# The attention loop of a fused transformer kernel in another order, with another opening

## The diff under test

The loads come in the order x of the first batch, context, Wk, Wq, x of two more batches, Wv, Wo, and the rest of x last. TensorE starts with the keys; v's product runs in four pieces of two batches between the first batches' query, scores and turns, and ScalarE instead of VectorE copies it out. Its copy lies in the space of the second expert's w2. The first norm's statistics are kept for all tiles and made in sets of one, one, one, three and two batches.

In the loop the router's turn and the router itself work on batch r-2 instead of r-1, positions and scatter on r-3 instead of r-2, so that there are B + 3 bodies. Each engine's steps are put in another order. The softmax's steps on VectorE are split (largest, less_max, sums, inverse), the slot is made by other small operations, and which rows were kept is found once after the loop.

```diff
+K_BANK = ((3, 7), (6, 3))
+V_BANK = (7, 6, 3, 7)
+SETS = ((0, 1), (1, 2), (2, 3), (3, 6), (6, B))
-        v0s, = carve(probT[0:TC].rearrange("p c s -> p (c s)"), [(HB, NH, B, DH)])
+        v0s, = carve(wbuf[0:TC, 3 * DK * F:], [(HB, NH, B, DH)])
...
         @block.tensor
             def body(r):
                 if n.valid:
                     scores(n, 0)
+                if p3.valid:
+                    positions(p3)
...
                 if n2.valid:
                     turn_in(n2)
+                if pp.valid:
+                    turn_router(pp)
                 if n.valid:
                     scores(n, 1)
                 if b.valid:
                     turn(b, 1, 0)
                     turn(b, 1, 1)
-                if r.shift(-2).valid:
-                    positions(r.shift(-2))
...
+                if pp.valid:
+                    router(pp)
+                if b.valid:
+                    turn(b, 1, 2)
                 if n2.valid:
                     proj(n2)
                 if b.valid:
-                    turn(b, 1, 2)
-                if p.valid:
-                    turn_router(p)
-                if b.valid:
                     attend(b)
-                if p.valid:
-                    router(p)
 
-            v0()
-            k0(0)
+            pe.wait_ge(ld["ctxT"], 16)
+            pe.wait_ge(ld["w0k"], 16)
+            k0(0, 0)
+            k0(1, 0)
             pe.wait_ge(consts.sem, CONSTS)
-            pe.wait_ge(eV, B)
             turn_in(first)
-            k0(1)
-            pe.wait_ge(ld["w0qo"], 32)
+            k0(0, 1)
+            pe.wait_ge(ld["w0q"], 16)
             proj(first)
+            scores(first, 0)
+            pe.wait_ge(ek0.sem, 1)
+            k0(1, 1)
+            pe.wait_ge(ld["w0v"], 16)
+            pe.wait_ge(ek0.sem, 2)
+            v0(0)
             turn_in(second)
+            pe.wait_ge(ek0.sem, 3)
+            v0(1)
+            scores(first, 1)
+            proj(second)
             pe.wait_ge(ek0.sem, 4)
-            scores(first, 0)
-            proj(second)
-            scores(first, 1)
+            v0(2)
+            pe.wait_ge(eV, 2)
+            v0(3)
...
         @block.vector
             def body(r):
+                if b.valid:
+                    inverse(b, 1)
+                if n.valid:
+                    largest(n, 0)
+                if p3.valid:
+                    place(p3, True)
                 if n.valid:
                     less_max(n, 0)
-                if pp.valid:
-                    choose(pp)
+                if p3.valid:
+                    place(p3, False)
                 if p.valid:
                     residual1(p)
                     norm2(p)
+                if r.n < 2:
+                    norm1(3 + r.n)
                 if n.valid:
                     sums(n, 0)
+                    largest(n, 1)
+                    inverse(n, 0)
                     less_max(n, 1)
                 if pp.valid:
-                    place(pp, True)
-                    place(pp, False)
-                if r.shift(3).valid:
-                    norm1(r.shift(3))
+                    choose(pp)
                 if n.valid:
                     sums(n, 1)
...
         @block.scalar
             def body(r):
-                if p.valid:
-                    copy_attended(p)
...
+                if pp.valid:
+                    copy_router(pp)
                 if b.valid:
                     copy_probs(b, 1, 0)
                     copy_probs(b, 1, 1)
+                if n3.valid:
+                    norm1(n3)
+                if b.valid:
+                    copy_probs(b, 1, 2)
+                if n2.valid:
+                    copy_proj(n2)
+                if n.valid:
+                    probs(n, 1)
+                if pp.valid:
+                    gate(pp)
+                if b.valid:
+                    copy_attended(b)
                 if p.valid:
                     norm2(p)
...
         @block.gpsimd
             def body(r):
                 if r.shift(2).valid:
                     keys(r.shift(2))
+                if r.n == 0:
+                    gp.wait_ge(vld, 16)
+                    values(r)
+                if r.shift(1).valid:
+                    values(r.shift(1))
+                if r.shift(-3).valid:
+                    scatter(r.shift(-3))
+                if r.n < 2:
+                    scales1(3 + r.n)
+                if r.shift(1).valid:
+                    normalise(r.shift(1), 0)
                 if r.shift(-1).valid:
                     scales_of(r.shift(-1), ln2, rs2, ap2, mv2, vare2, rstd2, nmean2, nmr2)
                 if r.shift(1).valid:
-                    values(r.shift(1))
-                    normalise(r.shift(1), 0)
-                if r.shift(-2).valid:
-                    scatter(r.shift(-2))
-                if r.shift(3).valid:
-                    scales1(r.shift(3))
-                if r.shift(1).valid:
                     normalise(r.shift(1), 1)
```

More of the change, by code:

```diff
@@ L200, in build @@
         rstd = sb("rstd", [P, 2])
+        st1 = sb("st1", [P, NT, 6])
+        mv1 = sb("mv1", [P, NT, 2])
+        vare1 = sb("vare1", [P, NT])
+        nmean1 = sb("nmean1", [P, NT])
+        nmr1 = sb("nmr1", [P, NT])
+        rstd1 = sb("rstd1", [P, NT])
         st2 = sb("st2", [P, 2, 6])
@@ L227, in build @@
         lm = sb("lm", [P, 2, E])
-        pos = sb("pos", [P, 2])
-        slot = sb("slot", [P, NT])
+        pos = sb("pos", [P, NT])
+        slot = sb("slot", [P, 2])
+        over = sb("over", [P, 2])
+        capc = sb("capc", [P, 2])
+        farc = sb("farc", [P, 2])
         keep = sb("keep", [P, NT])
-        skip = sb("skip", [P, 2])
         grec = sb("grec", [P, NT])
@@ L296, in build @@
         tan = stage("gates_tanh", 1)
-        ln1, rs1, ap1 = stage("ln1_statistics", 4), stage("ln1_rstd", 4), stage("ln1", 2)
+        ln1, rs1, ap1 = sem("ln1_statistics"), sem("ln1_rstd"), stage("ln1", 2)
         kb, vb = stage("keys_block_diagonal", 1), stage("values_block_diagonal", 1)
@@ L384, in _ @@
             xv = a["x"].rearrange("(t p) d -> p t d", p=P)
+            sp.dma_start(x[:, 0:2, :], xv[:, 0:2, :]).then_inc(ld["x0"], 16)
             sp.dma_start(ctxT[:], a["ctxT"]).then_inc(ld["ctxT"], 16)
+            sp.dma_start(w0[:, 1], a["w0"][:, 1]).then_inc(ld["w0k"], 16)
+            sp.dma_start(w0[:, 0], a["w0"][:, 0]).then_inc(ld["w0q"], 16)
+            sp.dma_start(x[:, 2:6, :], xv[:, 2:6, :]).then_inc(ld["x1"], 16)
             sp.dma_start(w0[:, 2], a["w0"][:, 2]).then_inc(ld["w0v"], 16)
[L387 to L390, removed]
+            sp.dma_start(w0[:, 3], a["w0"][:, 3]).then_inc(ld["w0o"], 16)
             for dst, src in ((wg[:], a["wg"]), (gates4[:], a["gates"].partition_broadcast(P)), (clips[:], a["clips"].partition_broadcast(P))):
                 sp.dma_start(dst, src).then_inc(ld["small"], 16)
-            sp.dma_start(x[:, 4:NT, :], xv[:, 4:NT, :]).then_inc(ld["x1"], 16)
+            sp.dma_start(x[:, 6:NT, :], xv[:, 6:NT, :]).then_inc(ld["x2"], 16)
             sp.dma_start(b1[:], a["b1"]).then_inc(ld["b1"], 16)
@@ L475, in _ @@
             const(gp.memset(zeroc[:], 0.0))
+            const(gp.memset(capc[:], float(CAP)))
+            const(gp.memset(farc[:], 2.0 * SLOTS))
             const(gp.memset(magicc[:], MAGIC))
@@ L548, in scatter, with scales1 @@
                                           oob_is_err=False).then_inc(scat[r.parity][t], 16)
[L550 to L554, removed]
+            mhalf_n, epsc_n, zeroc_n = (m[:, 0:1] for m in (mhalf, epsc, zeroc))
+            def scales1(i):
+                lo, hi = (2 * b for b in SETS[i])
+                at, shape = slice(lo, hi), [P, hi - lo]
+                gp.wait_ge(ln1, 2 * hi)
+                gp.tensor_tensor(nmean1[:, at], zeroc_n.broadcast_to(shape), mv1[:, at, 0], ALU.subtract).then_inc(rs1, 1)
+                gp.tensor_tensor(vare1[:, at], mv1[:, at, 1], epsc_n.broadcast_to(shape), ALU.add).then_inc(rs1, 1)
+                gp.wait_ge(rs1, 4 * i + 2)
+                gp.tensor_tensor(rstd1[:, at], vare1[:, at], mhalf_n.broadcast_to(shape), ALU.pow).then_inc(rs1, 1)
+                gp.wait_ge(rs1, 4 * i + 3)
+                gp.tensor_tensor(nmr1[:, at], nmean1[:, at], rstd1[:, at], ALU.mult).then_inc(rs1, 1)
+            first = Round(0, 0, B)
+            scales1(0)
+            gp.wait_ge(ek0.sem, 2)
+            keys(first)
+            scales1(1)
+            gp.wait_ge(ek0.sem, 4)
+            keys(Round(0, 1, B))
+            scales1(2)
             gp.wait_ge(vpad, 16)
             gp.memset(zerosid, NOBODY).then_inc(idset, 1)
[L557 to L564, removed]
+            normalise(first, 0)
+            normalise(first, 1)
             def body(r):
@@ L571, in body @@
                 if r.shift(1).valid:
-                    values(r.shift(1))
-                    normalise(r.shift(1), 0)
-                if r.shift(-2).valid:
-                    scatter(r.shift(-2))
```

(133 more changed lines are left out.)

15 lines of the change are left out of this document (7 added, 8 removed).

## The computation

```python
x = x + tanh(g_xattn[0]) * L0_xattn(layernorm(x), ctx)      # softmax(Q K^T / 4) V, then Wo
x = x + tanh(g_ffn[0])   * L0_ffn(layernorm(x), ...)        # 8 experts, top 1, capacity 256
x = x + tanh(g_xattn[1]) * L1_xattn(layernorm(x), ctx, ctx) # correlation by FFT, 5 best delays
x = x + tanh(g_ffn[1])   * L1_ffn(layernorm(x), ...)        # gated, fake-quantised

def L0_ffn(x):                                              # the part before the experts
    logits = x @ wg
    idx = argmax(softmax(logits));  mask = one_hot(idx, 8)
    position = cumsum(mask, axis=0) - 1;  mask = mask * (position < 256)
    dispatched = rows of x by (expert, position);  ...
```

## The kernel as it stood

| what | before |
|---|---|
| median of three runs | 488.89 us (488.36 to 489.2) |
| the profiled execution's own time | 489.45 us |
| span of its trace | 487.5 us |
| granted TensorE clock, mean of the span | 0.925 |
| TensorE busy | 410.9 us, 84% |
| VectorE busy | 269.7 us, 55% |
| ScalarE busy | 203.7 us, 42% |
| GpSimd busy | 213.7 us, 44% |

### One profiled run, no edit

The page is one execution under the profiler, slowest core; times in us unless marked ns, Lnnn a source line. Parts: engine busy times, 40 slices in busy tenths (PEclk is TensorE's granted clock), DMA queues, the critical chain, the costliest instruction groups (busy, mean ns, idle before and its releaser), DMA issues.

```text
span 487.5 us, 6505 instructions
## 1 busy us (share of the span) xinstructions
PE 410.9 (84%) x2128; PEld 309.4 (63%) x2128; DVE 269.7 (55%) x567; ACT 203.7 (42%) x373; POOL 213.7 (44%) x327
## 2 busy tenths in 40 slices
PE   4867997798887758999999999989996999398275
PEld 3646786676675534888888888657764788133132
DVE  1367778977975243543011100258768687459885
ACT  0434655755744421522222221354422345697561
POOL 4228656767646222121111111146775675264153
PEclk9987999999997885999999999989998999699697
DMA  8499800000000002555664520230000000000013
GB/s 270 139 338 388 295 2 14 9 24 23 1 22 25 21 19 77 163 190 186 226 226 153 187 94 31 83 121 1 1 1 1 0 0 1 0 2 1 0 65 108
DMA packets 20105, 42.72 MB, mean 88 GB/s; under 512 B 2359, under 2 KB 14482, under 8 KB 17900
## 3 DMA queue, kind: packets, MB, share of 16 engines
q1 hardware_dynamic: 18188, 37.06, 22.8%
q0 software_dynamic: 1888, 5.30, 3.1%
HBM read 31.56 MB, written 11.14 MB: 88 GB/s over the span
## 4 chain that ended last, share of the span: by engine, by line
PE 52%; DVE 19%; issue 12%; POOL 10%; ACT 5%; DMA 1%; POOLq 0%; DVEq 0%; SPq 0%; ACTq 0%
PE ps L686 40%; PE ps L762 3%; PE ps L725 3%; POOL wbuf L621 3%; POOL rstd L511 2%; PE ps L788 2%; DVE pool L1419 2%; DVE den L1428 2%; DVE mx L1413 2%; DVE mx L1414 1%; DVE wbuf L1644 1%; DVE wbuf L1783 1%; DVE pool L1422 1%; DVE hmaxs L1739 1%; DMA w0b<-in_w 1%
## 5 line engine op out<-in xcount | busy, mean ns | idle before, releaser
L686 PE MATMUL ps<-dspT,wbuf 128*128 128x256 f32 x256 | 57.9, 385 | 0.0
L686 PE MATMUL ps<-wbuf,pool 128*128 128x256 f32 x256 | 56.4, 379 | 0.0
L1263 ACT ACTIVATE pool<-ps,b 128x256 f32<-128x256 f32 x64 | 26.7, 470 | 70.5 <-PE ps L686 70.5
L1173 ACT ACTIVATE xn<-x,nmr,rstd 128x256 f32<-128x256 f32 (+1 forms) x64 | 35.0, 594 | 45.7 <-POOL nmr L513 44.1
L686 PEld LDWEIGHTS ps<-dspT,wbuf 128*128 128x128 f32 x256 | 49.0, 194 | 6.9 <-issue 0.3
L686 PEld LDWEIGHTS ps<-wbuf,pool 128*128 128x128 f32 x256 | 48.6, 190 | 6.6
L1587 DVE TENSOR_TENSOR pool<-ps,b 128x512 f32<-128x512 f32 x8 | 5.5, 692 | 84.8 <-PE ps L686 84.8
L596 POOL DMA_INDIRECT expert_rows_by_token<-pool,eids x16 | 15.7, 980 | 83.1 <-DVE pool L1587 80.7
L534 POOL TENSOR_TENSOR pool<-pool,rden 128x1232 f32<-128x1232 f32 x16 | 36.0, 2251 | 11.4 <-DVE rden L1432 11.3
L506 POOL TENSOR_TENSOR nmean<-zeroc,mv 128x2 f32<-128x2 f32 x32 | 7.0, 220 | 76.9 <-DVE mv L1400 76.9
L1155 ACT COPY pool<-ps 104x512 f32<-104x512 f32 x48 | 26.5, 585 | 23.4 <-PE ps L788 23.4
(11 more groups left out here) (217 smaller groups left out, 842.4 us busy)
## 6 DMA issues: line engine op xcount, KB each, us to landing
wbuf<-in_w SPq DMA_DIRECT2D x16, 1024.0 KB, 5.0
dispatched<-pool SPq DMA_DIRECT2D x4, 514.0 KB, 9.8
dsp<-dispatched SPq DMA_DIRECT2D x8, 257.0 KB, 5.7
expert_rows_by_token<-pool SPq DMA_DIRECT2D x4, 512.0 KB, 13.6
pool<-expert_rows_by_token SPq DMA_DIRECT2D x8, 256.0 KB, 4.5
out<-x SPq DMA_DIRECT2D x8, 256.0 KB, 2.1
x<-in_x SPq DMA_DIRECT2D x1, 1536.0 KB, 8.7
w0b<-in_w SPq DMA_DIRECT2D x4, 256.0 KB, 6.6
```

The source lines that it names most:

```text
L686: return pe.matmul(o, l, r, start=(k == 0), stop=(k == n - 1))
L1173: act.activation(dst(t), x[:, r.n * 2 + t, :], ACT.Identity, bias=nr[:, t:t + 1], scale=rr[:, t:t + 1]).then_inc(ap.sem, 1)
L1263: act.activation(hid[:, r.parity, f], ps[:, 2 + f // 2, (f % 2) * CAP:(f % 2 + 1) * CAP], ACT.Gelu_apprx_tanh, bias=b1[:, bass.ds(r.n * FK ...
```

## Forecast, written ahead of the run

It took TensorE's work to bound the opening, and TensorE's wait for VectorE's lm to hold up the loop. 488.9 - 7 (opening) - 7 (loop) + 2 (tail) = 477 us, range 469 to 485.

## On the chip

The kernel now needs 4.0% less time.

The changed kernel is faster: 0.9602 of the time before, 95% interval 0.9555 to 0.9648, which is 469.4 us against 488.85. Of its four runs two took 468.05 and 470.62 us at a mean granted TensorE clock of 0.936 and 0.919, and two took 477.51 and 479.33 at 0.906; the ratio is that of the first two, while the median of all four is 474.06. The forecast was 477 (469 to 485).

The account below looks back on a forecast made before the run.

Parts of the forecast that it names:

- The loop's term: In the loop: TensorE's 9.0 us wait for VectorE's lm goes, rounds fall from 17.28 to near 16.0; about 7 us won.
- The opening's term: Ahead of the loop: v's product moves behind the first scores, so the loop opens at about 31; 7 us won.
- The drain's term: In the tail: one more round drains, the router's short chain, partly hidden under other work; 2 us lost.
- The other side: In the loop: GpSimd's early scatter and ScalarE's second norm lengthen rounds by 2 us, ending near 498; chance of slower 0.08.

## Review

### Why the total came out, and two of its three terms did not

**The main cause.** The new order of the loop made the kernel faster. With the old opening and the new loop the kernel took 0.9637 of the time before, 17.7 us less; with the new opening and the old loop 1.0014, no difference. Both of these keep the first norm's statistics in batches, which give nothing in the old order; no run takes them out of the new one. The steady round fell from 17.28 to 14.76 us, and from the first to the last of the attention's eight residuals 115.7 us became 94.2. VectorE's work in a round hardly changed (14.40 and 14.10 us); what went is its waiting for TensorE's scores, 10.7 us between 60 and 140 us before and 0.5 after.

**Why the old round was 17 us: two rings.** A ring is a chain of waits that comes back, one or more rounds later, to the step on which it began. A loop over several engines, each with a fixed order of steps, turns as slowly as its slowest ring, and the old order had two of nearly one length. The first, in the chain of waits of the kernel before:

```profile
111.57 1.06 DVE mx L1413
112.63 0.39 DVE mx L1414
...
113.04 1.12 DVE pool L1419
114.16 0.38 DVE pool L1422
114.55 0.09 DVE lm L1482
...
114.78 0.63 PE ps L821 x4
115.40 3.73 PE ps L686 x32
119.13 1.56 PE ps L762 x12
```

VectorE reads the positions (`lm`) only behind the second half of the softmax, the router's turn on TensorE (L821) waits for that because both use one bank of PSUM (`ps`, where TensorE's products lie), and the next scores (L762), for which VectorE waits, come behind it. The second ring goes from VectorE's slots over GpSimd's scatter and the first norm's scales to ScalarE's norm, its copy of the attended rows, and the output projection. It shows on ScalarE, whose norms waited 16.9 us for GpSimd's scales between 66 and 140 us of the kernel before.

With the first ring alone opened, by putting the positions into another bank, a round took 17.02 us and the kernel 4.6 us less. With the second alone opened, as the batched statistics of the first norm do in the old loop behind the new opening, it took 17.16 us (in the one round of that trace with a granted clock of 1.00) and the kernel nothing less; the first ring is still in its chain of waits. With both opened in the old order it took 15.81 us, and the kernel 0.9791 of the time before (0.9739 to 0.9844), 10.2 us less.

So the two rings account for 1.47 of the 2.52 us that went from a steady round. Of the whole loop they account for less: with both opened its residuals took 108.2 us, 7.5 of the 21.5 us won, and the first residual came 3.0 us earlier. The rest, 1.0 us a round and most of the 8.1 us that the new order won in the last two rounds, was not taken apart further. One part of it is in the rows: in the kernel before TensorE waited 4.4 us for `lm` up to 149.2 us, the granted clock was 0.50 in 148 to 152 us, and the next product with v took 5.00 us; in the changed kernel the product in the last round took 2.81 us at 1.00.

The place of ScalarE's second norm matters too: with this norm alone moved back ahead of ScalarE's copies, the round took 21.64 us and the kernel 519.7. That shows a new ring, over GpSimd's normalising, and not one of the two old ones.

**The loop's term** (7 us: rounds of 16.0 instead of 17.28 us over five to six rounds, because TensorE's wait of 9.0 us for `lm` would go) had a right wait and a wrong size. The wait lies in a real ring, but only 4.6 of its 9.0 us are in the steady rounds between 60 and 140 us; 4.4 are one wait behind them. Taken away alone it gave 0.26 us a round and 4.6 us in the kernel, because the second ring, which has no large row in TensorE's waits, stood right behind. The change opened both, and more: the steady rounds came to 14.76 and not 16.0, the last two rounds, which had no price of their own, gave 8.1 us, and the loop won 21.5 us from first to last residual instead of 7. The forecast round is near that of the two opened rings in the old order (15.81), but it was argued from one ring. In the new order VectorE sets the round: with 1.1 us less work for it (sums over 16 of 77 keys for the second tiles) the round is 14.16, with TensorE busy throughout.

**The opening's term** (7 us: the loop opens near 31 instead of 38 us) failed in its last step. The scores did start 9.8 us earlier, near 15 as forecast, and the first turn of probabilities came at 29.84, a little before the forecast 31. What the forecast left out is the other input of the attention: v goes through DRAM, and its store began at 29.05 instead of 16.67 us, because v's product had been put behind the first scores. At the first product with v 2.2 us were left of 9.8. Of these the old loop shows nothing in the kernel's time (1.0014), and with the new loop the two openings took 0.9602 and 0.9637, with intervals that overlap. Nor did a longer lead help: with the wait for v taken from the first two batches the loop ran 2.9 us ahead, and 2.6 of them went behind it, where TensorE was granted less clock (0.60 against 1.00 in 134 to 138 us, 0.53 against 0.92 in 154 to 158).

**The drain's term** (2 us lost to the added round) held: from the last residual to the key spectrum 12.7 us became 14.9. With the new opening and both rings opened in the old loop, without the added round, it was 12.3.

**The other side** (rounds longer by 2 us, because the scatter now stands early and the second norm waits for a scatter of the same round) did not happen: the norm comes last on ScalarE, and no wait of it is in the trace between 84 and 124 us. The 519.7 us with the norm put back show what such an order can cost, but there the norm waited for its scales behind GpSimd's normalising, and not for the scatter.

So the total came out within its range because two errors partly cancelled: the opening was priced too high by 5 to 7 us and the loop too low by 14. That is luck, and it was just enough: 469.4 us lies 0.4 us above the lower end of the range.

### What to carry to other kernels

Before a wait is priced, follow the ring in which it lies round to where it starts, and look for a second ring of the same length: the engine whose waits one reads may show only one of them. Here TensorE's wait was 4.6 us over four steady rounds, and taking it away alone gave 0.26 us a round; ScalarE's waits showed the other ring. Look also where a wait lies: a total over "five rounds" can be half one wait at the end. An early start wins no more than the latest of the inputs that meet downstream; moving one product behind another moves everything that hangs on it. And when a loop's order is changed, check what each step has ahead of it on the engine that feeds it: here one norm ahead of ScalarE's copies, with its scales behind a long step on GpSimd, cost 50 us (469.4 to 519.7).

### What the runs showed of the hardware

A wait of some us can cost twice, when TensorE's clock is low behind it. In the run in which VectorE summed only 16 of 77 keys for the second tiles, TensorE was granted 0.51 of full speed in 48 to 52 us, behind the wait for v, and the 24 instructions of the first product took 5.27 us. In the changed kernel's trace, with the same wait, the low clock fell earlier (0.50 in 36 to 40 us), it was 1.00 again from 44 us on, and they took 2.81. So the wait is not enough to tell the cost. The lower of the two levels, 1.2 GHz, shows plainly in the drain of the changed kernel: the granted clock is 0.50 in 158 to 162 us, when TensorE was busy for 0.29 us, after four us in which it was busy for 2.21. It comes back with work: in the run with those shorter sums TensorE was busy through 48 to 52 us, and the clock was 1.00 in 52 to 56. The Trainium skill, page "TensorE: Matmul & The Clock Gate", section "What's actually happening", says that the throttled state is the default and activity releases it; these rows agree.

A full matmul row does not mean that nothing is left. In the changed kernel TensorE shows 14.76 us busy of a round of 14.76, and 14.34 of 14.77 in the next; with VectorE relieved the rounds took 14.15 and 14.16. The Trainium skill, "Perfetto Trace Analysis", section "Identifying the Most-Contended Engine", calls matmul busy time a poor measure of the distance to the limit, because pipelined instructions look smaller in the trace. The rounds agree that the row is a poor measure, but here it was too full and not too small. The chain of waits, which in these rounds runs over VectorE, busy 14.10 us of 14.76, named the limit better.
